# Attention queries and keys kept as unsplit float32, scores as float32 matmuls on row halves

**Profiler page.** The page is one execution under the profiler, slowest core; times in us unless marked ns, Lnnn a source line. Parts: engine busy times, 40 slices in busy tenths (PEclk is TensorE's granted clock), DMA queues, the critical chain, the costliest instruction groups (busy, mean ns, idle before and its releaser), DMA issues.

```text
span 1287.3 us, 33461 instructions
## 1 busy us (share of the span) xinstructions
PE 1253.4 (97%) x9460; PEld 922.8 (72%) x9460; DVE 1007.1 (78%) x3685; ACT 1053.8 (82%) x3159; POOL 876.7 (68%) x1692
## 2 busy tenths in 40 slices
PE   5999999999999999999999999999999999998998
PEld 2777777777777777777777777777777777775776
DVE  6877878787878778787878787787878787776996
ACT  2888888888888888888888888888888888886886
POOL 5576767667676767677676767676776767675563
PEclk8999999999999999999999999999999999999999
DMA  7000000000000000000000000000000000000111
GB/s 216 2 2 2 2 1 0 1 0 1 0 1 0 0 1 0 1 0 1 0 1 0 1 1 0 1 0 1 0 1 0 1 1 0 2 2 1 41 41 50
DMA packets 12419, 12.10 MB, mean 9 GB/s; under 512 B 544, under 2 KB 10016, under 8 KB 12192
## 3 DMA queue, kind: packets, MB, share of 16 engines
q1 hardware_dynamic: 12320, 11.16, 2.9%
HBM read 6.96 MB, written 4.19 MB: 9 GB/s over the span
## 4 chain that ended last, share of the span: by engine, by line
PE 89%; DVE 8%; issue 2%; ACT 0%; POOL 0%; DMA 0%; DVEq 0%; POOLq 0%; ACTq 0%
PE bank L489 18%; PE bank L459 18%; PE bank L471 17%; PE bank L173 14%; PE bank L175 10%; PE bank L174 10%; DVE xn L805 2%; DVE o_lo L787 1%; DVE stats L793 1%; DVE x_all L951 1%; PE bank L413 1%; DVE s_lo L787 1%; PE bank L435 1%; DVE xnt_lo L787 0%; DVE work L817 0%
## 5 line engine op out<-in xcount | busy, mean ns | idle before, releaser
L298 POOL TENSOR_SCALAR work<-work,inv_sum 128x192 f32<-128x192 f32 (+1 forms) x1024 | 446.3, 455 | 315.5 <-DVE inv_sum L829 315.4
L631 ACT ACTIVATE work<-work,neg_max 128x192 f32<-128x192 f32 (+1 forms) x1024 | 480.7, 475 | 0.0
L817 DVE CUSTOM_DVE_ANT_0 work<-bank,mask 128x192 f32<-128x192 f32 (+1 forms) x1024 | 335.6, 384 | 94.9 <-PE bank L459 75.4
L471 PE MATMUL bank<-ident,work 128*128 128x128 f32 x2048 | 265.2, 272 | 1.6 <-POOL work L298 1.4
L471 PEld LDWEIGHTS bank<-ident,work 128*128 128x128 f32 x2048 | 238.6, 140 | 37.7 <-POOL work L298 2.8
L489 PE MATMUL bank<-work,v 128*64 128x256 f32 (+1 forms) x2048 | 250.3, 365 | 7.6 <-issue 7.4
L312 POOL TENSOR_TENSOR o_lo<-o_f,o_hi 128x256 fp32r<-128x256 f32 x256 | 189.7, 741 | 21.3
L631 ACT ACTIVATION_READ_ACCUMULATOR work<-work,neg_max 128x1 f32 x1024 | 196.6, 192 | 0.0
L489 PEld LDWEIGHTS bank<-work,v 128*64 128x64 f32 x2048 | 126.2, 136 | 80.1 <-issue 11.9
L459 PE MATMUL bank<-k_hi,q_hi 64*128 64x192 f32 (+1 forms) x1024 | 168.5, 326 | 0.2 <-DVE row_max L817 0.2
L869 DVE COPY work<-bank 128x448 f32<-128x448 f32 x256 | 157.4, 615 | 1.8 <-PE bank L471 1.8
(11 more groups left out here) (103 smaller groups left out, 2236.1 us busy)
## 6 DMA issues: line engine op xcount, KB each, us to landing
out<-x_all SPq DMA_DIRECT2D x16, 256.0 KB, 2.3
work<-in_wgt SPq DMA_DIRECT2D x1, 1536.0 KB, 6.6
x_all<-in_x SPq DMA_DIRECT2D x2, 256.0 KB, 4.9
late_raw<-in_wot SPq DMA_DIRECT2D x1, 512.0 KB, 7.7
late_raw<-in_fw SPq DMA_DIRECT2D x2, 256.0 KB, 7.8
work<-in_w1t SPq DMA_DIRECT2D x1, 64.0 KB, 2.5
work<-in_w2t SPq DMA_DIRECT2D x1, 64.0 KB, 2.9
bias<-in_biases SPq DMA_DIRECT2D x1, 16.0 KB, 2.6
```

The costliest lines, as they stand in the source:

```text
L298: last = pool.tensor_scalar(a, a, inv_sum[:, s % 4, 2 * hd + i:2 * hd + i + 1], 1.0, ALU.mult, ALU.mult)
L471: last = pe.transpose(t_ps[hd][:, SEQ * n + P * i:SEQ * n + P * (i + 1)], probs[:, s % 4, hd, SEQ * i + P * j:SEQ * i + P * (j + 1)], iden ...
L631: last = act.activation(a, a, ACT.Exp, bias=neg_max[:, s % 4, n:n + 1], scale=SCALE, accum_out=row_sum[:, s % 4, n:n + 1])
L817: last = dve.tensor_tensor_reduce(out=probs[:, s % 4, hd, SEQ * i:SEQ * i + KEYS[i]], in0=s_ps[hd][:, M_OFF[i]:M_OFF[i] + KEYS[i]], in1=ma ...
```

**Old kernel.**

| | before |
|---|---|
| median of 3 runs | 1291.34 us (1291.06 to 1291.96) |
| profiled execution, its own time | 1289.1 us |
| its span | 1287.3 us |
| granted TensorE clock, mean | 0.995 |
| PE busy | 1253.4 us (97%) |
| PEld busy | 922.8 us (72%) |
| ACT busy | 1053.8 us (82%) |
| DVE busy | 1007.1 us (78%) |
| POOL busy | 876.7 us (68%) |

**Task.**

```python
h = silu(layernorm(x) @ W1.T + b1) @ W2.T + b2          # 128 channels
q, k, v = split(h @ Wg.T + bg, 3)                       # 16 heads of 64
dots = einsum('bhid,bhjd->bhij', q, k) * 64 ** -0.5
dots = where(j >= i + 64, -inf, dots)                   # window mask
out = einsum('bhij,bhjd->bhid', softmax(dots), v)
x = x + out @ Wo.T + bo
x = x + gelu(layernorm(x) @ w1 + b1) @ w2 + b2          # 512 hidden
```

**Patch.** Queries and keys are written out of PSUM once each, in float32 with the bias added: the queries by ScalarE, the keys by VectorE. The score product of a head is one float32 matmul instead of three float32r ones.

```diff
-        q_hi = sb("q_hi", [P, 2, GROUP], F32R)
-        q_lo = sb("q_lo", [P, 2, GROUP], F32R)
-
-        k_hi = sb("k_hi", [P, 2, GROUP], F32R)
-        k_lo = sb("k_lo", [P, 2, GROUP], F32R)
+        q_all = sb("q_all", [P, 2, GROUP])
+        k_all = sb("k_all", [P, 2, GROUP])
...
                 for i in range(2):
                     queries = slice(b * SEQ + i * P, b * SEQ + (i + 1) * P)
                     keys = slice(b * SEQ, b * SEQ + KEYS[i])
-                    for n, (q, k) in enumerate(((q_hi, k_hi), (q_hi, k_lo), (q_lo, k_hi))):
-                        for hd in range(2):
-                            head = slice(hd * HEAD_DIM, (hd + 1) * HEAD_DIM)
-                            last = pe.matmul(s_ps[hd][:, M_OFF[i]:M_OFF[i] + KEYS[i]], q[head, p % 2, queries],
-                                             k[head, p % 2, keys], start=n == 0, stop=n == 2)
+                    for hd in range(2):
+                        head = slice(hd * HEAD_DIM, (hd + 1) * HEAD_DIM)
+                        last = pe.matmul(s_ps[hd][:, M_OFF[i]:M_OFF[i] + KEYS[i]], q_all[head, p % 2, queries],
+                                         k_all[head, p % 2, keys], start=True, stop=True)
                 last.then_inc(s_done, 1)
...
                 if kind == "q":
                     act.wait_ge(q_done, it * 8 + i + 1)
-                    identity(q_hi[:, i % 2, :], ps[:, :], B_QKV + i).then_inc(q_hi_ready, 1)
-                elif kind == "k":
-                    act.wait_ge(k_done, it * 8 + i + 1)
-                    identity(k_hi[:, i % 2, :], ps[:, :], B_QKV + PAIRS + i).then_inc(k_hi_ready, 1)
+                    identity(q_all[:, i % 2, :], ps[:, :], B_QKV + i).then_inc(q_ready, 1)
...
-                if kind == "q":
-                    dve.wait_ge(q_hi_ready, it * 8 + i + 1)
-                    low(q_lo[:, i % 2, :], ps[:, :], q_hi[:, i % 2, :], B_QKV + i).then_inc(q_ready, 1)
-                elif kind == "k":
-                    dve.wait_ge(k_hi_ready, it * 8 + i + 1)
-                    low(k_lo[:, i % 2, :], ps[:, :], k_hi[:, i % 2, :], B_QKV + PAIRS + i).then_inc(k_ready, 1)
+                if kind == "k":
+                    dve.wait_ge(k_done, it * 8 + i + 1)
+                    dve.tensor_scalar(k_all[:, i % 2, :], ps[:, :], bias[:, B_QKV + PAIRS + i:B_QKV + PAIRS + i + 1],
+                                      None, ALU.add).then_inc(k_ready, 1)
```

More of the change, by code:

```diff
@@ L148, in preln_block @@
         m2_done, h_hi_ready, h_ready = sem("m2_done"), sem("h_hi_ready"), sem("h_ready")
-        q_done, q_hi_ready, q_ready = sem("q_done"), sem("q_hi_ready"), sem("q_ready")
-        k_done, k_hi_ready, k_ready = sem("k_done"), sem("k_hi_ready"), sem("k_ready")
+        q_done, q_ready = sem("q_done"), sem("q_ready")
+        k_done, k_ready = sem("k_done"), sem("k_ready")
         v_done, v_ready = sem("v_done"), sem("v_ready")
```

**Effect.** Change in run time: +0.65%.

| | before | after |
|---|---|---|
| median | 1291.34 us (1291.06 to 1291.96) | 1299.84 us (1299.0 to 1300.79) |
| ratio, with its 95% interval | | 1.0065 (1.0048 to 1.0083) |
| profiled execution, its own time / span | 1289.1 / 1287.3 us | 1300.79 / 1298.8 us |
| granted TensorE clock, mean | 0.995 | 0.992 |
| PE busy | 1253.4 us | 1272.7 us |

The kernel became slower by 8.5 us, 0.65%, although ScalarE is busy for 62 us less and VectorE for 75 us less.

The account below looks back on a forecast made before the run. TensorE was taken to bound the kernel: a score stretch of 0.83 us instead of 0.90 saves 0.07 us in 256 slots, 18 us, rounded to 15, and lighter copies nothing, giving 1276 us, 8 times in 10 between 1256 and 1322 us.

Parts of the forecast that it names:

- TensorE bounds the attention part, and every slot counts.: Attention part: TensorE works back to back, 0.90 us of scores and 0.91 us of values a slot, so scores count 256 times.
- Row halves overlap in float32, so that streaming takes 0.77 us.: Score matmuls: 1,792 columns of records, 1.55 us one after the other, stream in 0.77 us if row halves overlap.
- The rival: Scores: the heads' records overlap only partly, slot streams 0.99 us, ends near 1.03, 1324 us; chance of slower 0.32.
- Entering and leaving cost half of the values' 0.14 us, so that the whole stretch is 0.83 us.: Score stretch: pays about half the values' 0.14 us of entering and draining, giving 0.83 us, 0.07 us less a slot.
- The sums: Score stretch: 0.77 us plus about half of 0.14 taken as 0.83; 18 us saved over 256 slots, rounded to 15.
- The row of before: Profile row of the scores before the change: twelve narrow matmuls take 0.90 us a slot, compared with 0.83 after.
- Less work on VectorE and ScalarE is worth nothing.: Copies out of PSUM: dropping a 750 ns low part and a 681 ns copy per pair of heads gains nothing.
- The window that I read: Profile stretch of 200 us in which PE waited only 1.1 us before the values, counted as nothing.

**Why the prediction was wrong.**

The forecast was 1276 us, 15 us faster, within 1256 to 1322 us; measured were 1299.84 us, 8.5 us slower. The time lay within the range, but the sign was wrong.

The main cause of the outcome: the score work stands on TensorE's nearly unbroken chain in each of the 256 slots (a slot is one sequence and one pair of heads). From the start of its first record in the profile (a float32 matmul shows as two records, one in float32r as one) to that of the first record of the values it takes 957 ns in float32, where the three float32r products took 886 ns. That is 18.2 us more in 256 slots. Both are computed on row halves: each head's matmul uses 64 of the array's 128 rows. The lighter copies out of PSUM gave 9 us of it back. Each part was changed alone: with the float32 matmuls alone the kernel took 1306.43 us, with the lighter copies alone 1282.47 us, with both 1299.84, with neither 1291.34.

- *TensorE bounds the attention part, and every slot counts.* Right. The score stretches of the profiled executions sum to 236.6 us before and 245.1 us after, and the difference of 8.5 us is that of the medians.
- *Row halves overlap in float32, so that streaming takes 0.77 us.* Right. The records of the two heads start 6 or 7 ns apart, and issuing the four matmuls twice made a slot 0.757 us longer. The rival, that a head's second record blocks the other head's first, did not come about. The Trainium skill says the same of tiles in general, in "TensorE: Matmul & The Clock Gate", Measured speedup vs the span model: matmuls on different tiles of the array take the time of one, and some 4 ns more for the issue of each further tile; the starts in the traces here lie 3 to 7 ns apart.
- *Entering and leaving cost half of the values' 0.14 us, so that the whole stretch is 0.83 us.* This is the step that failed. The scores paid 0.20 us on top of streaming: the first pair of records took 266 ns where 163 is its pace, and the step from the last pair to the values took 312 ns where 216 is its pace. I had halved the cost because another float32 stretch follows, but the number type has little part in it: in float32r the same two steps cost 81 and 87 ns, 0.17 us. What counts is the layout. The scores use row halves, the values column halves and everything else the full array, so each stretch pays for a new one. With one score matmul for both heads on the full array, instead of one for each head on row halves, which leaves out the heads' separate scores, the kernel took 1251.2 us in one run: the 48.6 us saved are 0.19 us a slot. Half of that is the 0.10 us of the first pair. The other half lies ahead of the scores, where the prediction's sum had no term, and is the same in both kernels: from a float32r matmul to the float32 transposes, both on the full array, the usual 0.23 us pass, but from a float32r matmul to scores on row halves 0.33 us, whether these are float32 or float32r. The values do not pay less for their place between other stretches: their first pair took 267 ns where 216 is its pace, and the projection followed their last pair after 263 ns where 163 is its pace, together 0.15 us. The Trainium skill states in "TensorEngine Tiling (Array Packing)", Key Properties, that a change of the tiling mode drains TensorE. The trace agrees in that the load of the first weights is hidden behind the work ahead only where the layout stays: behind a change it starts 2 ns ahead of its matmul in the median.
- *The sums.* The 0.77 us and half of 0.14 us add up to 0.84 us and not 0.83, which gives the 15 us directly. For the rival, 0.99 us of streaming with the same 0.07 us would be 1.06 us and not 1.03. Neither slip changes the account.
- *The row of before already carried such a cost, and I compared across it.* Before, the same entry and exit are within the stretch: 193 ns for a pair whose pace is 112, and 206 ns for one whose pace is 119, together 0.17 us. So the two ways should have been compared by their inner pace, about 0.71 us against 0.76, plus 0.17 against 0.20. That gives 0.07 us a slot slower. From the trace of before alone, 0.77 us of streaming and the same 0.17 us would have given 0.94 us, an estimate of 0.05 us a slot slower, which has the right sign. The inner pace of the twelve float32r matmuls is not set by their columns alone. A float32r matmul of 512 columns follows another after 0.23 us, 0.45 ns a column, by which 192 columns take 86 ns, but the pairs of 192 came every 112 ns. The likely pacer is the weight load, as 256 columns take only 119 ns; this was read from the trace and not tried. By the Trainium skill, "TensorE: Matmul & The Clock Gate", LDWEIGHTS (loading the stationary operand), a load takes the number of columns divided by 1.2 in ns, whatever the rows, which is 107 ns for these 128 columns as an estimate; the distances of 109 to 115 ns between the pairs of 192 fit that.
- *Less work on VectorE and ScalarE is worth nothing.* Wrong, by 9.0 us. The window that I read had 1.1 us of idle time before the values in 200 us, which is already some 6 us over the 1124 us of the attention part, and I put it at nothing. Over the whole span there were 7.4 us in 19 waits, and by the starts of the records 9.3 us in 22 slots. Sixteen of them, 0.45 us each and 7.3 us in all, are the twelfth slot of each group of 16: the eleventh has neither an output projection nor a further task and lasts only 3.56 us, where the others take 4.3 us or more. The values of the twelfth need the transposed probabilities, which VectorE copies out of PSUM right behind the keys' low part, and that low part waits for ScalarE's high part. ScalarE's high part and VectorE's timeline before:

```profile
572.76 0.69 ACT L622 ACTIVATE k_hi<-bank,bias 128x512 fp32r<-128x512 f32 x1 [0.40 <-PE bank L175]
573.49 0.75 DVE L788 SCALAR_TENSOR_TENSOR k_lo<-bank,bias,k_hi 128x512 fp32r<-128x512 f32 x1 [0.75 <-ACT k_hi L622]
574.15 0.61 DVE L869 COPY work<-bank 128x448 f32<-128x448 f32 x1
```

The copy ends at 574.76 us, and the values start at 574.87 us, 0.45 us behind their usual place. After the change, in the same slot of a group, the keys' copy is as long as the low part was, 0.75 us, but it starts as soon as VectorE is free, and the copy of the probabilities ends at 580.03 us, 0.23 us before the values start at 580.26 us:

```profile
578.35 0.17 DVE L822 RECIPROCAL inv_sum<-row_sum 128x4 f32<-128x4 f32 x1
578.53 0.75 DVE L828 TENSOR_SCALAR k_all<-bank,bias 128x512 f32<-128x512 f32 x1
579.41 0.62 DVE L860 COPY work<-bank 128x448 f32<-128x448 f32 x1
```

That the lighter copies remove these stalls is shown by the two kernels that changed one part each: 22 stalls before, 19 with the float32 matmuls alone, none with the lighter copies alone. That the wait for ScalarE's part does it, rather than VectorE's load as a whole, is read from the trace and was not tried alone.

**What to carry to other kernels.**

Compare two ways of computing a product by the distance of record starts inside the stretch, and count the entry and exit of a new array layout once for each way, whatever the number type (inside the stretch here 0.20 us in float32 and 0.17 us in float32r, and 0.09 us more ahead of it in both). Fewer passes did not help here, as four float32 matmuls on row halves streamed for 0.76 us and the twelve float32r ones for only 0.71 us. An engine that is idle for over a fifth of the time can still hold up the bounding one in a single short slot of each period, so count the waits over a whole period and over the whole span before calling its relief worthless.

**What the runs showed of the hardware.**

- Going from the full array to row halves cost 93 ns ahead of the first matmul (327 instead of 234 ns behind a projection, 203 instead of 109 ns behind transposes) and 103 ns in its first pair. With this entry taken away in 256 slots the kernel was 48.6 us faster. Going on from row halves to column halves cost about as much ahead of the values (312 instead of 216 ns), and also when the scores came from the full array (309 ns).
- The excess of the first pair behind a change of layout was 103 ns where the matmuls have weights of 128 columns (the scores) and 51 ns where they have 64 (the values: 267 instead of 216 ns). That the weight load makes it up is likely and was not tried.
- Two float32 matmuls on the two row halves ran fully side by side, 192 columns in 163 ns and 256 in 216 ns a record pair, which is the pace of one record on the full array (162 and 216 ns).
- Three float32r products of 192 columns came every 112 ns and those of 256 every 119 ns, with 139 ns for the first: a third more columns cost hardly more time.
